# A fused FFN, long-convolution and MLP layer on one core: preparation reordered, y kept by channel block, first MLP group loaded apart

### What is the reference?

```python
x = x + 0.5 * ffn(layernorm(x))             # fft over channels, complex matrix, real(ifft), + bias
x = x + attn(layernorm(x))
x = x + 0.5 * ffn(layernorm(x))             # the same ffn once more

def attn(x):
    h = layernorm(x) * norm1_w + norm1_b
    K = mix @ exp(-(softplus(log_tau) * softplus(log_dt))[:, None] * t)   # 64 states, 2048 taps for each channel
    y = causal_convolution(h, K) + D * h                                  # along time, each channel by itself
    x = x + y
    g = layernorm(x) * norm2_w + norm2_b
    return x + gelu(g @ fc1_w.T + fc1_b) @ fc2_w.T + fc2_b                # 512 -> 2048 -> 512
```

### What does the change do?

- **Preparation.** D is added to the first tap column by VectorE (`k_skip`), in place of TensorE's one-hot matmuls. The fourth spectrum block uses banks 4, 5, 0, 1 and no longer waits for the taps to be read out; that reading and mixw go behind `a_transposed(3)`; the fc1 peaks and scales1 go ahead of it. The third matrix product waits for k_low. The order of the fc1 work on ScalarE and VectorE changes. POOL's `w1_mix(0)` is cut: the third step waits for all six `w1_low`, the fourth comes behind `reduce_peaks(2)` and waits for mlow. The parts of half k = 1 are made one or more tile slots later.
- **y by channel block.** `y_scratch` is (block, partition, tile, 128 channels), so that a store's rows and a group's load are contiguous for each partition and block; the y buffer in SBUF has the same order. Stores are issued one step earlier.
- **First group.** Its loads stand at step 62, ahead of the last taps; `load_w1(6)` goes behind the loop. The second half of its z2 has a place of its own. Four of the eight last y stores are issued ahead of the transposes, four behind. POOL's residual sums of the first group wait for all of z2. The residual is summed in the order 0, 2, 1, 3 in all groups.

The core of the diff:

```diff
-    y_dram = nc.dram_tensor("y_scratch", (TILES, P, C), F32, kind="Internal").ap()
+    y_dram = nc.dram_tensor("y_scratch", (BLOCKS, P, TILES, BLK), F32, kind="Internal").ap()
...
-        ybuf = buffer(at2 + 2 * size)
+        ybuf = area(at2 + 2 * size, size).rearrange("p (b j c) -> p j b c", b=BLOCKS, j=GT)
...
+        z2_other = taps_flat[:, 2 * one_block:2 * one_block + PROD * 2 * CB].rearrange("p (n s c) -> p n s c", n=PROD, s=2)
+        R_ORDER = (0, 2, 1, 3)
+        def z2_place(g, half):
+            return z2_other if is_first(g) and half else z2_parts
+        def at_bank(oc, i):
+            return bank((4 if oc % 2 else 0) + i if oc < 3 else (4, 5, 0, 1)[i])
...
         V_STEPS = ("at0 nx sp dt q_high q_low p_high p_low carry at1 peaks0 bound0 e0 r0 scales0 vecs "
-                   "at2 k_high k_low mixw pkw peaks1 at3 e1 r1 scales1 m0 m1 m2 m3 bound2 e2 r2 "
+                   "at2 pkw peaks1 e1 r1 scales1 at3 k_skip k_high k_low mixw m0 m1 m2 m3 bound2 e2 r2 "
...
@@ SP
-                sp.dma_start(y_dram[at, :, blk * BLK:(blk + 1) * BLK].rearrange("t p c -> p t c"),
-                             stage[:, at, :]).then_inc((y_stored[i], y_stored[i], y2_stored, y3_stored)[blk], 16)
+                sp.dma_start(y_dram[blk, :, at, :], stage[:, at, :])\
+                  .then_inc((y_stored[i], y_stored[i], y2_stored, y3_stored[i % 2])[blk], 16)
...
+                if o == OBLOCKS - 2:
+                    load_first()
...
-                blk, i = divmod(o - 5, per)
+                blk, i = divmod(o - 4, per)
...
-                if o > 3 * per and o % 2 == 0:
+                if 3 * per < o < OBLOCKS - 2 and o % 2 == 0:
                     load_w1((o - 3 * per) // 2 - 1)
...
+            load_w1(6)
             load_w1(7)
...
             sp.wait_ge(y_staged, OBLOCKS)
-            for i in range(8):
+            for i in range(0, 8, 2):
                 store_y(BLOCKS - 1, i)
...
             for half in range(2):
                 turn_z2(0, half)
-            sp.wait_ge(y3_stored, 16 * 8)
+            for i in range(1, 8, 2):
+                store_y(BLOCKS - 1, i)
+            for half in range(2):
+                sp.wait_ge(y3_stored[half], 16 * 4)
...
@@ POOL
+            def w1_mix(k, some):
...
+                    if n == 2 and k == 0:
+                        pool.wait_ge(w1_low_a, 6)
+                    if n == 3 and k == 0:
+                        pool.wait_ge(prep_v, V["mlow"])
...
             reduce_peaks(0)
             reduce_peaks(1)
             x_power(0, 0)
-            w1_mix(0)
+            w1_mix(0, range(3))
             reduce_peaks(2)
...
+            w1_mix(0, range(3, 4))
...
                 if early == (0, 0):
                     w1_low_part(0, 2, N2)
+                if early == (0, 1):
                     w1_low_part(0, 3, S4)
-                if early == (0, 1):
-                    w1_mix(1)
-                if early == (1, 0):
+                    w1_mix(1, range(4))
+                if early == (1, 1):
                     for n, i in enumerate((S1, S3, N2, S4)):
                         w1_low_part(1, n, i)
...
+                if is_first(g):
+                    pool.wait_ge(z2_low, 6)
                 for j in range(GT):
-                    pool.wait_ge(r_sum, 4 * g + j + 1)
+                    pool.wait_ge(r_sum, 4 * g + R_ORDER.index(j) + 1)
...
+                if p == 4 and not lower and is_first(g):
+                    pool.wait_ge(y3_stored[1], 16 * 4)
...
@@ ScalarE
-            w1_scale(0, range(4))
+            w1_high(A11)
+            w1_scale(0, range(2))
+            w1_high(A12)
             m_even(0)
-            w1_high(A11)
+            w1_scale(0, range(2, 4))
             m_even(1)
-            w1_high(A12)
+            w1_high(A22)
             m_even(2)
-            w1_high(A22)
             w1_mixed_high(0, 0, S1)
+            w1_mixed_high(0, 1, S3)
             m_even(3)
...
-                if half or not is_first(g):
+                if not is_first(g):
                     act.wait_ge(gt_turned[i], 16 * (2 * g + half))
...
@@ VectorE
+            done(dve.tensor_tensor(k_psum[:, 0, :], k_psum[:, 0, :], skip, ALU.add), "k_skip")
...
+            w1_low(0, A11)
+            w1_low(1, A12)
             m_whole(0)
             x_shift(0, 0)
-            w1_low(0, A11)
             m_whole(1)
-            w1_low(1, A12)
             m_whole(2)
             w1_low(2, A22)
             m_whole(3)
...
@@ TensorE
-                        last = pe.matmul(taps_psum[:, c, 0:half], drow_c[:, c, :], onehot[:, 0:half], start=False,
-                                         stop=c % 4 == 3, skip_group_check=True)
...
                     if oc == 3 and i == 2:
-                        pe.wait_ge(prep_v, V["k_low"])
+                        pe.wait_ge(prep_v, V["at2"])
...
             for i in range(KC):
+                if i == 2:
+                    pe.wait_ge(prep_v, V["k_low"])
```

More of the change, by code:

```diff
@@ L282, in build @@
         y_stored = [sem(f"y_stored{i}") for i in range(8)]
-        y2_stored, y3_stored = sem("y2_stored"), sem("y3_stored")
+        y2_stored, y3_stored = sem("y2_stored"), [sem(f"y3_stored{i}") for i in range(2)]
         w1_loaded, fc2b_loaded = sem("w1_loaded"), sem("fc2b_loaded")
@@ L1211, in _ @@
             split_bias()
+            dve.wait_ge(prep_a, A["sum3"])
+            done(dve.tensor_tensor(peak_k[:, :], peak_k[:, :], colsb[:, HC:HC + KC], ALU.mult), "pkw")
+            own("pkw")
+            done(peak_of(4, peak_k[:, :]), "peaks1")
+            x_stats(Tile(0, 0, 0, 0, 0), range(GT))
+            dve.wait_ge(peaks_reduced, 2)
+            exponents(1, peak_all[:, 4:5], 1)
+            dve.tensor_scalar(scale(C_W1), bounds[:, 0:1], 2.0 ** -12, None, ALU.mult)
+            done(dve.tensor_scalar(n2ws[:, :], colsb[:, HC:HC + KC], bounds[:, 4:5], 2.0 ** 12, ALU.mult, ALU.mult),
+                 "scales1")
+            a_transposed(3)
             dve.wait_ge(prep_pe, E["taps"])
@@ L1220, in _ @@
             done(dve.tensor_scalar(mix_s[:, :], mix_s[:, :], scale(C_MIX), None, ALU.mult), "mixw")
-            dve.wait_ge(prep_a, A["sum3"])
-            done(dve.tensor_tensor(peak_k[:, :], peak_k[:, :], colsb[:, HC:HC + KC], ALU.mult), "pkw")
-            own("pkw")
-            done(peak_of(4, peak_k[:, :]), "peaks1")
-            a_transposed(3)
-            dve.wait_ge(peaks_reduced, 2)
-            exponents(1, peak_all[:, 4:5], 1)
-            dve.tensor_scalar(scale(C_W1), bounds[:, 0:1], 2.0 ** -12, None, ALU.mult)
-            done(dve.tensor_scalar(n2ws[:, :], colsb[:, HC:HC + KC], bounds[:, 4:5], 2.0 ** 12, ALU.mult, ALU.mult),
-                 "scales1")
-            x_stats(Tile(0, 0, 0, 0, 0), range(GT))
             aggregate(0, x_bn, x_aggr, 0)
@@ L1622, in _ @@
             mixed_shift(0)
-            for j in range(GT):
+            for j in R_ORDER:
                 residual(0, j, 0)
```

155 lines of the change are left out of this document (79 added, 76 removed).

### What did one profiled run look like?

One profiled execution on the slowest core, in us unless ns is written; L12 is line 12 of the kernel. 1 busy time (PEld: TensorE's weight loads), 2 busy tenths in 40 slices (PEclk: granted clock), 3 DMA queues, 4 the chain that ended last, 5 costly groups with the idle time before them and its releaser, 6 DMA issues.

```text
span 2078.0 us, 34662 instructions
## 1 busy us (share of the span) xinstructions
PE 1893.0 (91%) x12416; PEld 1185.6 (57%) x12416; DVE 1390.8 (67%) x2456; ACT 918.9 (44%) x1509; POOL 970.0 (47%) x690
## 2 busy tenths in 40 slices
PE   7866677589966999999999999999999999999999
PEld 6433333267645576665756657475665757656574
DVE  4777899867884667656566665657666566665663
ACT  3555677855654243332433424253342424433250
POOL 0665777654443353443535434353543425444351
PEclk9988999889987999999999999999999999999999
DMA  7154233249994223143232323323132232313321
GB/s 254 61 220 177 110 121 122 69 136 283 262 348 119 56 62 67 51 77 97 62 62 57 76 57 78 82 62 63 56 78 65 74 77 62 70 48 77 76 41 41
DMA packets 282956, 210.63 MB, mean 101 GB/s; under 512 B 193058, under 2 KB 227490, under 8 KB 280995
## 3 DMA queue, kind: packets, MB, share of 16 engines
q1 hardware_dynamic: 282788, 208.35, 36.0%
HBM read 103.97 MB, written 66.56 MB: 82 GB/s over the span
## 4 chain that ended last, share of the span: by engine, by line
PE 75%; DVE 9%; DMA 5%; issue 5%; POOL 2%; ACT 2%; SPq 1%; DVEq 0%; ACTq 0%; POOLq 0%
PE psum L1888 32%; PE psum L1844 28%; PE psum L1751 8%; DMA arena<-in_x 3%; PE psum L1802 3%; PE psum L1793 1%; PE psum L1714 1%; DVE bn L1173 1%; DVE arena L1335 1%; DVE bn L1343 1%; PE psum L1811 1%; DVE ring L1389 1%; SPq L496 1%; DVE taps L1307 1%; POOL arena L662 1%
## 5 line engine op out<-in xcount | busy, mean ns | idle before, releaser
L1888 PE MATMUL psum<-arena 128*128 128x512 f16 x3072 | 668.3, 379 | 0.0
L1844 PE MATMUL psum<-arena 128*128 128x256 f16 x5376 | 599.5, 274 | 43.7 <-DMA arena<-taps 33.3
L1844 PEld LDWEIGHTS psum<-arena 128*128 128x128 f16 x5376 | 525.8, 98 | 120.7 <-issue 45.7
L1888 PEld LDWEIGHTS psum<-arena 128*128 128x128 f16 x3072 | 300.3, 98 | 355.9
L1751 PE MATMUL psum<-m_parts,taps 128*128 128x512 f16 x1536 | 354.1, 386 | 80.3 <-DVE taps L1307 78.7
L766 POOL TENSOR_SCALAR arena<-ring,sc 128x512 f16<-128x512 f32 x192 | 297.9, 1563 | 158.5 <-ACT ring L1016 153.1
L642 POOL TENSOR_TENSOR va<-va,mhalf 128x4 f32<-128x4 f32 x79 | 86.7, 1101 | 546.4 <-DVE va L1166 530.5
L1751 PEld LDWEIGHTS psum<-m_parts,taps 128*128 128x128 f16 x1536 | 149.4, 99 | 259.4 <-issue 95.6
L1030 ACT ACTIVATE ring<-psum 128x256 f32<-128x256 f32 x96 | 36.8, 383 | 362.9 <-PE psum L1844 352.6
L1609 DVE SCALAR_TENSOR_TENSOR arena<-ring,sc,arena 128x512 f16<-128x512 f32 x192 | 177.5, 924 | 11.8 <-POOL arena L766 11.8
L766 POOL TENSOR_SCALAR arena<-spare,sc 128x512 f16<-128x512 f32 x64 | 99.2, 1562 | 182.5 <-ACT spare L1016 180.5
(11 more groups left out here) (193 smaller groups left out, 2423.1 us busy)
## 6 DMA issues: line engine op xcount, KB each, us to landing
arena<-in_x SPq DMA_DIRECT2D x16, 1024.0 KB, 9.8
x_scratch<-arena SPq DMA_DIRECT2D x16, 1024.0 KB, 4.3
taps<-taps_copies SPq DMA_DIRECT2D x64, 256.0 KB, 4.1
y_scratch<-arena SPq DMA_DIRECT2D x32, 512.0 KB, 6.0
arena<-y_scratch SPq DMA_DIRECT2D x15, 1024.0 KB, 5.8
arena<-x_scratch SPq DMA_DIRECT2D x15, 1024.0 KB, 5.5
out<-arena SPq DMA_DIRECT2D x15, 1024.0 KB, 4.4
taps<-taps_copies SPq DMA_DIRECT2D x64, 128.0 KB, 4.4
```

The costliest lines, as they stand in the source:

```text
L1844: last = pe.matmul(chain(p), w1_sb[i][:, a, k, p * P:(p + 1) * P], gt[:, 4 * i + 2 * b + k, :], start=start and n == 0, stop=stop and n == ...
L1888: last = pe.matmul(bank(4 + j % 2), hid[:, a, hc, j * P:(j + 1) * P], w2_sb[:, b, hc, :], start=(p == 0 and not lower and n == 0), stop=(p ...
```

### How fast was the old version?

| | us |
|---|---|
| median of 3 runs (lowest, highest) | 2082.71 (2082.7, 2084.4) |
| the profiled execution: its time | 2079.76 |
| the profiled execution: its span, first to last instruction | 2078.0 |
| TensorE busy in the span | 1893.0 (91%) |
| VectorE busy | 1390.8 (67%) |
| ScalarE busy | 918.9 (44%) |
| POOL busy | 970.0 (47%) |
| mean granted TensorE clock | 0.970 of full |

### What happened to the run time?

Faster: a run takes 0.74% less time than it did.

The changed kernel takes 2066.9 us in the median of its runs against 2083.6 of the kernel before: ratio 0.9926, 95% interval 0.9914 to 0.9939, so 16.65 us less. The profiled execution lies at 2064.8 us of span against 2078.0, which is 13.2 less.

What follows compares the result with a forecast made beforehand. The MLP was taken as a TensorE-bound 1436 us block, with time to gain only ahead of it. Span 2078.0 + 5.9 - 5.5 - 9.0 = 2069.4, 8.6 less; median 2074.1, range 2066 to 2081 us.

Steps and rivals of the forecast that it cites:

- Preparation, +5.9 predicted: Before the convolution: late weight parts end later, delaying the first tap copy and whole stage 5.9 us (-1.2 to +8).
- The program switch: POOL, between third mixing step and peak reduction: changing program idles it 7 us, no longer hidden; reduction at 73.
- the late weight parts: POOL, preparation: four low parts wait for VectorE's statistics, end 5.9 us later and hold up the first tap copy.
- Convolution, -5.5 predicted: Convolution: cheaper, earlier y stores remove part of VectorE's 9.6 us of waits; 5.5 us less (2 to 9).
- the worth of the longer pieces: Convolution y stores: 4 KB pieces instead of 512 B make stores a quarter cheaper; within the -5.5 us.
- no late step waits for taps now, so there is some cover: Convolution's end: first group's loads ahead of last taps do little harm; without cover TensorE stands once, about 2.0 us.
- Boundary, -9.0 predicted: Convolution to MLP: four stores instead of eight ahead of transposes, z2 ready earlier; TensorE restarts 9 us sooner (5 to 10.5).
- MLP, nothing predicted: MLP: order kept but for the residual sums, which TensorE hides; no change in time.
- rival 1: Preparation: POOL's program switch stays hidden, stage gains 1.2 us; 15.7 less in all, 2067; chance 0.13.
- Rival 2: Convolution and boundary: longer pieces bring nothing; -1 and -7 us there, 2.1 less in all, 2080.6; chance 0.14.
- rival 3: Boundary: transposes still come late, gain there only 4 us; 3.6 less in all, 2079; chance 0.06.
- rival 4: Convolution y stores: rows 32 KiB apart write at half rate, 41 us more; about 2125; chance 0.06.

Runs made afterwards that it cites:

- e7_place32: Changed kernel with 32 idle semaphore increments first in TensorE's program, putting back all of the code shift; ratio 0.9992 to the kernel before.
- e1: Changed kernel with 16 idle semaphore increments first in TensorE's program, putting back half of the code shift; ratio 0.9937 to the kernel before.
- e2: Changed kernel with the first MLP group's eight loads issued behind the last tap load instead of ahead of it; ratio 0.9935 to the kernel before.
- e5: Kernel before with the change's preparation alone, y as before; ratio 0.9986.
- e12: Changed kernel with all eight stores of the last y block ahead of the six transposes; ratio 0.9933 to the kernel before.
- e4: Kernel before with only the y part of the change, its preparation kept; ratio 0.9990.
- e8: Kernel before with the y part, and without the 8 matmuls that add skip term D (D left out of the result); ratio 0.9927.
- e3c_copies_wide: Changed kernel with each of the four tap copies cut into 16 outer pieces, so it uses all DMA engines; 2033.8 us, ratio 0.9781 to the kernel before.
- e11_wide_first_last: Changed kernel with tap copies in 16 pieces and the first group's loads behind the last tap load; 2032.9 us, ratio 0.9783 to the kernel before.
- e9_before_place80: Kernel before with 80 idle semaphore increments first in TensorE's program, nothing else changed; ratio 1.0003.
- e10: Kernel before with only the tap copies cut into 16 outer pieces, so they use all DMA engines; ratio 0.9859.

### Why was the prediction right, and where it wasn't?

**Side and range.** 2066.9 lies in 2066 to 2081, on the likeliest side. The size does not follow from the sum: it is the boundary (right) plus a term that I had at nothing, while the convolution gained nothing. That the median lies in the range is luck: by the ratio of run e7_place32, the same change with its code at the old place, it would have been some 0.9992 x 2083.6 = 2081.9 us by my estimate, at the far end of the range or beyond it.

**Preparation, +5.9 predicted, +0.9 measured.** The steps were right in kind, the sizes off by some us each. POOL in order of time, changed kernel:

```profile
59.98 2.34 POOL L683 TENSOR_TENSOR arena<-arena 128x1024 f32<-128x1024 f32 x1 [2.99 <-DVE arena L1288]
68.33 0.39 POOL L659 PARTITION_ALL_REDUCE peak_all<-peak  x1 [6.01 <-issue]
...
101.28 2.01 POOL L663 TENSOR_TENSOR va<-va,mhalf 128x4 f32<-128x4 f32 x2 [3.41 <-DVE va L1200]
103.27 8.37 POOL L687 TENSOR_TENSOR arena<-arena 128x1024 f16<-128x1024 f32 x4
```

The program switch stands bare as forecast, 6.0 us for my 7, but the third mixing step ends at 62.3 for my 66: the reduction comes at 68.3 and not at 73, 5.8 us ahead of the kernel before and not 1. I had taken that 1 us off the late weight parts; the statistics that they wait for came with the reduction, at 101.3 and not at 106.5, so they start at 103.3 and not at 107.5, and end 1.4 us later than before and not 5.9. So the path was right, and what failed is the size of the lead that went into it. The two rows of SP's queue that answer and the earlier trace rows bear out the rest:

```profile
118.40 0.72 SPq L450 DMA_DIRECT2D taps_copies<-taps_scratch  x1
...
125.53 0.38 SPq L464 DMA_DIRECT2D arena<-in_x  x1
```

First copy 1.5 us later, the load behind it lands at 148.1 for 147.1, and 5.8 us saved on the reduction are worth nothing to the stage, which ends 0.9 later. Even that is no more than executions differ by: with the new preparation the convolution starts at 421.3 to 425.3 in six profiles (changed kernel, runs e1, e2, e5, e7, e12), with the old one at 422.6 to 424.5 in three (before, e4, e8). Run e3c_copies_wide shows that this chain holds the stage.

**Convolution, -5.5 predicted, +1.4 measured.** Two steps failed. The first is the worth of the longer pieces: at the fourth step from the end the convolution had taken 2.0 us less than before (601.28 - 423.51 against 602.38 - 422.63), not 5.5. The waits of VectorE for the second MLP weight, from which I took the term, were to be mostly gone and fell little from the earlier trace rows:

```profile
DVE sc L1438 <- DMA arena<-in_fc2t: 5.3, 5, 2.2
...
DVE bounds L1449 <- DMA spare<-peak_scratch: 2.7, 1, 2.7
```

Packets fell from 38349 to 17211, but a y store takes 6.0 us to land in either kernel and the DMA engines' share goes from 87.0 to 84.4% only. DMA from 423 to 600 us, kernel before and then changed:

```profile
DMA packets 38349, 44.97 MB, mean 254 GB/s; under 512 B 2758, under 2 KB 27462, under 8 KB 38331
q1 hardware_dynamic: 38331, 44.70, 87.0%
```
```profile
DMA packets 17211, 45.34 MB, mean 256 GB/s; under 512 B 2784, under 2 KB 3111, under 8 KB 17193
q1 hardware_dynamic: 17193, 45.08, 84.4%
```

Here the rule that I had weighed and set aside was the better guide: the Trainium skill ("DMA: Bandwidth & Descriptors", Specifications) has line rate from 512 B on, and in this stretch the trace agrees. The 306 against 424 GB/s from which I argued was still no false reading. Behind the convolution, with little else under way, the last block's stores moved at 414 to 422 GB/s in pieces of 4 KB (run e12_stores_ahead), with the DMA engines full both times (share 1.06, 1.01 and 1.03 there). In that stretch the measurement speaks against the rule. Why the pieces count there and so little in the convolution no run shows.

The second is "no late step waits for taps now, so there is some cover": the eight loads hold SP's queue for 4 us and the last taps come 2.67 us late. From the fourth step from its end on the convolution loses 3.3 us against the kernel before. With these loads behind the taps it takes 182.8 and 183.2 us (runs e2_first_last and e11_wide_first_last), against 184.7 to 186.5 in the four kernels with the old y; that is what the y part was worth there, under the -5.5.

**Boundary, -9.0 predicted, -9.5 measured**, but the step that set my number was the lesser one. I ended the wait by the order of the DMAs, four stores that no longer stand ahead of the transposes; run e12_stores_ahead gives these 1.6 us. What the prediction said of VectorE's chain beside that came true. It starts 1.2 us behind the last matmul and not 2.9. Its four residual sums, which ran beside POOL's adds, now run alone (kernel before, then changed):

```profile
617.61 4.75 DVE L1497 SCALAR_TENSOR_TENSOR arena<-arena,beta 128x512 f32<-128x512 f32 x4
```
```profile
618.17 2.73 DVE L1531 SCALAR_TENSOR_TENSOR arena<-arena,beta 128x512 f32<-128x512 f32 x4
```

And the second half of z2 needs no transposes first. The last rows of both halves in the changed kernel, against 627.20 for the first half and 637.12 for the second in the kernel before:

```profile
623.75 0.95 DVE L1559 TENSOR_TENSOR taps<-psum,taps 128x768 f16<-128x768 f32 x1
...
627.74 0.95 DVE L1559 TENSOR_TENSOR taps<-psum,taps 128x768 f16<-128x768 f32 x1
```

So I put the other 8 us down to these, with some share for the 4 KB pieces, by which the stores are issued and gone sooner. No run parts them from each other.

**MLP, nothing predicted, -6.0 measured.** "The MLP keeps its order" is true and was no reason. The five stops of 1.7 to 2.1 us were in the list of waits of the kernel before, its fourth line, and I passed over them because the change has no line there. With the code put back where it lay, 0.9992 is left of 0.9926. So in the medians almost the whole gain comes from 32 instructions that no longer stand ahead of the loop in TensorE's program, which nobody intended. The rest of the change saves some 7 us ahead of the MLP in the profiles, yet with the code at its old place the heads cost more with the y part than without (10.8 to 11.0 us and four blocks at the lower clock, against 9.1 to 9.5 and one), which eats most of that. Why they are longer with the y part, at the same 83 packets, stays open.

**Rivals.** The switch wasn't hidden (rival 1). Rival 2's mechanism held for the most part in the convolution and not at the boundary. The transposes came in time (rival 3). A pitch of 32 KiB did nothing to the stores, 6.0 us as before (rival 4).

### What carries over to other kernels?

Read every line of the list of waits, also those of stages that the change doesn't touch: a stop named "issue" at a loop's head can move with any instruction added or removed ahead of it, so compare the count of instruction packets before crediting an edit, and run a version with idle instructions put back. Before moving work ahead of a transfer, look at how many DMA engines the transfer keeps busy: four tap copies cut into 16 pieces each were worth nearly twice the whole change. When a chain is moved earlier, the lead at its head goes into all that hangs on it: a reduction set 4.7 us too late spoiled one of my terms.

### What did the runs show of the hardware that I had not expected?

- The same loop costs TensorE 0.7 to 1.1 us of idling per pass (its own stop and the one for VectorE behind it) or 1.7 to 2.3, by where its code begins (1.0 to 1.4 in run e9_before_place80). 16 instructions ahead of it made no difference, 32 did. The kernels with 1.7 us and more (before, e4, e7, e10) have 83 instruction packets of 16 KB in the MLP, the ten others 78.
- Some of the longer stops are followed by a stretch at a granted clock near 0.53 (a window of 3.6 us above) and some are not (2.31 us idle without, 2.03 with, in the same run); where they are, the stop costs 1.6 us more.
- 32 semaphore increments at the start of TensorE's program delayed nothing, 80 of them the first matmul by 5.1 us and the first tap matmul by 4.3.
- A DRAM to DRAM copy of 2 MB with four outer pieces keeps 0.28 of the DMA engines busy for some 20 us; one with 16 landed in 9.9 to 14.1 us. Behind four copies of the first kind ScalarE waited 76 us for a weight store to land.
- Eight stores of 512 KB took SP 16.93 us to issue in pieces of 512 B and 3.94 in pieces of 4 KB, and moved at 306 against 414 to 422 GB/s; in the convolution, among loads, such a store landed in 6.0 us either way.
- VectorE's four residual sums took 4.75 us beside POOL's adds and 2.73 without them.
